# Two attentions and two local-attention stacks on one core: the first weights of a stack fetched and split in the stage ahead, and ScalarE's exponentials of the first attention placed ahead of its side work

## What was changed

1. The loads of a stack's first weights and scales, their rounding on ScalarE, their low parts on GpSimd and the four rotary tables on VectorE are taken out of the stack's start and put into the last group of attention A (for S0) and the last pair of attention B (for S1), at fixed units. Buffers that are still in use there (those of parity 1) and those that the early weights lie over (parity 0) trade places in SBUF.
2. Clearing `kT` and `V[1]` goes from VectorE, behind the norm, to GpSimd, behind the attention's last sum.
3. ScalarE's first splits of the stack's input wait for their own block of the norm, not for all four.
4. In attention A, ScalarE does both exponentials of the next unit before the side items of this one.

```diff
-        QH = [[sb(f"QH0{hh}", [128, S], F32R, mem) for hh in range(4)],
-              [sb(f"QH1{hh}", [128, S], F32R, mem) for hh in range(4)]]
+        QH = [QH0, [sb(f"QH1{hh}", [128, S], F32R, mem) for hh in range(4)]]
...
+        def sp_ahead(sp, call):
+            load_q(sp, 0)
+            load_k(sp, 0)
+            load_scales(sp, 0)
+            sp.wait_ge(s["w_lo_done"], START + third_of(call, 0, 1))
+            load_v(sp, 0)
...
+        def act_ahead(act, call, n):
+            if n == 18:
+                round_q(act, call, 0)
+                round_k(act, call, 0)
+            if n == 26:
+                round_v(act, call, 0)
...
                     if hi > 0 and lo == 0:
-                        act.wait_ge(s["stack_in"], START + NB * (call + 1) * 2)
+                        act.wait_ge(s["stack_in"], START + 2 * (NB * call + c // 4 + 1))
...
-            round_q(0)
-            round_k(0)
-            round_v(0)
             read_steps(act, call, step, 8)
...
+        def rest_of_third(pool, call, layer, nth, raw_w, i):
+            cols = slice(i * INNER, (i + 1) * INNER)
+            pool.wait_ge(s["w_hi_done"], START + third_of(call, layer, nth))
+            pool.tensor_tensor(w_lo[:, cols], raw_w[:, :], w_hi[:, cols].bitcast(F32), ALU.subtract)\
+                .then_inc(s["w_lo_done"], 1)
+
+        def pool_ahead(pool, call, n):
+            if n == 19:
+                rest_of_third(pool, call, 0, 1, w_raw[0], 0)
+            if n == 21:
+                rest_of_third(pool, call, 0, 2, w_raw[1], 1)
+            if n == 27:
+                rest_of_third(pool, call, 0, 3, w_raw[0], 2)
+
+        def pool_clear(pool):
+            pool.memset(kT[:, :, :], 0.0)
+            pool.memset(V[1][:, :], 0.0).then_inc(s["stack_out"], 1)
...
-            rest_of_third(0, 1, w_raw[0], 0)
-            rest_of_third(0, 2, w_raw[1], 1)
-            rest_of_third(0, 3, w_raw[0], 2)
...
+        def dve_ahead(dve, call):
+            dve.wait_ge(s["scales_in"], START + 96 * ((DEPTH + 1) * call + 1))
+            for i, name in enumerate(names_of):
+                dve.tensor_tensor(rot[i]..., const(name)..., qk_scales[:, i:i + 1, :]..., ALU.mult)\
+                   .then_inc(s["tables_done"], 1)
...
# attention A, ScalarE
             for at, (g, n) in enumerate(A_ALL):
                 qb, k = A_UNITS[n]
-                c0 = max(0, 128 * (k - 4 * qb))
-                for half in range(2):
-                    act.wait_ge(s["a_s"], START + 2 * at + half + 1)
-                    if at >= 2:
-                        act.wait_ge(s["a_pv"], START + at - 1)
-                    act.activation(Pa[(2 * at + half) % 4]..., slot[half]..., ACT.Exp).then_inc(s["a_exp"], 1)
-                    if half:
-                        if k == 0 and at:
-                            take_output(NB * g + qb - 1)
-                        if turn_beside(g, n) is not None:
-                            act_turn(act, turn_beside(g, n))
+                if k == 0 and at:
+                    take_output(NB * g + qb - 1)
+                if at + 1 < len(A_ALL):
+                    exponential(at + 1, 0)
+                    exponential(at + 1, 1)
+                for place in range(4):
+                    if place == 2 and turn_beside(g, n) is not None:
+                        act_turn(act, turn_beside(g, n))
                     if g + 1 < A_GROUPS:
-                        for place in ((0,), (1, 2, 3))[half]:
-                            for j in items_beside(n, place):
-                                act_item(act, g + 1, j)
+                        for j in items_beside(n, place):
+                            act_item(act, g + 1, j)
+                if g == A_GROUPS - 1 and "S0" in stages:
+                    act_ahead(act, 0, n)
...
# attention B, last pair: GpSimd behind the sum of unit n, VectorE at unit 20, ScalarE behind unit n
+                    if p == PAIRS - 1 and "S1" in stages:
+                        pool_ahead(pool, 1, n)
...
# the norm into a stack, VectorE
-            dve.memset(kT[:, :, :], 0.0)
-            dve.memset(V[1][:, :], 0.0).then_inc(s["stack_out"], 1)
```

More of the change, by code:

```diff
@@ L132, in build @@
         mem = ExitStack()
+        QH0 = [sb(f"QH0{hh}", [128, S], F32R, mem) for hh in range(4)]
+        KT0 = sb("KT0", [128, S], F32R, mem)
+        V40 = sb("V40", [128, NCH, 4, 32], F32, mem)
         x_nat = sb("x_nat", [128, NCH, D], F32, mem)
@@ L142, in build @@
         scaled = sb("scaled", [128, 2, 1024], F32, mem)
-        QH = [[sb(f"QH0{hh}", [128, S], F32R, mem) for hh in range(4)],
-              [sb(f"QH1{hh}", [128, S], F32R, mem) for hh in range(4)]]
+        QH = [QH0, [sb(f"QH1{hh}", [128, S], F32R, mem) for hh in range(4)]]
         Q4 = sb("Q4", [128, 2, 512], F32R, mem)
-        KT = [sb(f"KT{i}", [128, S], F32R, mem) for i in range(2)]
-        V4 = [sb(f"V4{i}", [128, NCH, 4, 32], F32, mem) for i in range(2)]
+        KT = [KT0, sb("KT1", [128, S], F32R, mem)]
+        V4 = [V40, sb("V41", [128, NCH, 4, 32], F32, mem)]
         part_max = sb("part_max", [128, NCH, 4, 4], F32, mem)
@@ L160, in build @@
         mem = ExitStack()
+        QA0 = [sb(f"QA0{h}", [128, S], F32R, mem) for h in range(2)]
+        QB0 = [sb(f"QB0{h}", [66, S], F32R, mem) for h in range(2)]
+        KA0 = sb("KA0", [128, S], F32R, mem)
+        KB0 = sb("KB0", [66, S], F32R, mem)
+        Vb0 = sb("Vb0", [128, NCH, 64], F32, mem)
         b_wq = sb("b_wq", [128, INNER], F32, mem)
@@ L170, in build @@
         b_rstd = sb("b_rstd", [128, 8 * NB], F32, mem)
[L173 to L177, removed]
+        QA = [QA0, [sb(f"QA1{h}", [128, S], F32R, mem) for h in range(2)]]
+        QB = [QB0, [sb(f"QB1{h}", [66, S], F32R, mem) for h in range(2)]]
+        KA = [KA0, sb("KA1", [128, S], F32R, mem)]
+        KB = [KB0, sb("KB1", [66, S], F32R, mem)]
+        Vb = [Vb0, sb("Vb1", [128, NCH, 64], F32, mem)]
         b_pmax = sb("b_pmax", [128, 32, 4], F32, mem)
@@ L192, in build @@
         w_lo = sb("w_lo", [128, 3 * INNER], F32R, mem)
+        qk_scales = sb("qk_scales", [128, 4, DH], F32, mem)
+        rot = [sb(f"rot{i}", [128, NCH * DH], F32, mem) for i in range(4)]
         Wo = sb("Wo", [128, 8, D], F32, mem)
@@ L197, in build @@
         ffn_cols = sb("ffn_cols", [128, 3], F32, mem)
-        qk_scales = sb("qk_scales", [128, 4, DH], F32, mem)
-        rot = [sb(f"rot{i}", [128, NCH * DH], F32, mem) for i in range(4)]
         x_hi = [sb(f"x_hi{i}", [128, 128], F32R, mem) for i in range(4)]
@@ L389, in third_of @@
             return 3 * (DEPTH * call + layer) + i
-        def sp_stack(sp, call):
[L392 to L412, removed]
@@ new lines, in load_q, with load_k, load_v @@
+        def load_q(sp, layer):
+            sp.dma_start(w_raw[0][:, :], A["Wqkv"][bass.ds(layer, 1), :, 0:INNER].rearrange("a p n -> p (a n)"))\
+              .then_inc(s["wqv_raw_in"], 16)
+        def load_k(sp, layer):
+            sp.dma_start(w_raw[1][:, :], A["Wqkv"][bass.ds(layer, 1), :, INNER:2 * INNER]
+                         .rearrange("a p n -> p (a n)")).then_inc(s["wk_raw_in"], 16)
+        def load_v(sp, layer):
+            sp.dma_start(w_raw[0][:, :], A["Wqkv"][bass.ds(layer, 1), :, 2 * INNER:3 * INNER]
+                         .rearrange("a p n -> p (a n)")).then_inc(s["wqv_raw_in"], 16)
@@ new lines, in load_scales @@
+        def load_scales(sp, layer):
+            for j, name in enumerate(("q_scale", "k_scale")):
+                row = A[name][bass.ds(layer, 1), :].rearrange("a n -> (a n)")
+                sp.dma_start(qk_scales[:, 2 * j, :], row.partition_broadcast(128))\
+                  .then_inc(s["scales_in"], 16)
+                for x in range(2):
+                    sp.dma_start(qk_scales[:, 2 * j + 1, 32 * x:32 * x + 32],
+                                 row[32 - 32 * x:64 - 32 * x].partition_broadcast(128))\
+                      .then_inc(s["scales_in"], 16)
@@ L461, in layer @@
                     sp.wait_ge(s["w_lo_done"], START + t + 3)
-                    load_q(following)
+                    load_q(sp, following)
                 for c in range(NCH):
@@ L465, in layer @@
                         sp.wait_ge(s["w_lo_done"], START + t + 4)
-                        load_v(following)
+                        load_v(sp, following)
                         if after is not None:
                             sp.wait_ge(s["w_lo_done"], START + t + 5)
-                            load_k(after)
+                            load_k(sp, after)
                     if c == 2 and not first:
@@ L474, in layer @@
                         sp.wait_ge(s["tables_done"], START + TABLES * call + 4 + 16 * L)
-                        load_scales(0 if following is None else following)
+                        load_scales(sp, 0 if following is None else following)
                     if c == 6 and not first:
@@ L494, in layer @@
                     window_values(g, c)
-            load_q(0)
-            load_k(0)
```

(85 more changed lines are left out.)

## What the kernel has to compute

```python
x = x + attn_a(_layernorm(x), w_qkv, w_out)        # 16 heads of 8, causal, 2048 x 2048
x = x + stack(_layernorm(x), ...)                  # S0
x = x + attn_b(_layernorm(x), ...)                 # 16 query heads of 64 in 4 groups of keys, 2048 x 2048
x = x + stack(_layernorm(x), ...)                  # S1, the same weights as S0

def stack(x):
    for i in range(6):
        # qkv = shift_tokens(x) @ Wqkv[i], Wqkv[i] is 128 x 3072; q, k: l2norm, times q_scale / k_scale,
        # rotary with cos, sin and a scale by position; attention in windows of 32 with one look back
        x = attn_layer(shift_tokens(x), Wqkv[i], q_scale[i], k_scale[i], Wo[i]) + x
        x = ffn_layer(shift_tokens(x), ln_g[i], ln_b[i], W1[i], b1[i], W2[i], b2[i]) + x
    return x
```

## The kernel as it stood

| what | value |
|---|---|
| time, median of 3 runs | 6340.26 us (6337.4 to 6353.97) |
| the profiled execution's own time | 6351.3 us |
| its span | 6349.5 us |
| busy share of the span: TensorE, VectorE, ScalarE, GpSimd | 90%, 73%, 53%, 68% |
| attention A, about | 0 to 844 us |
| stack S0 with its norm, starts about | 845 us |
| attention B, last unit done about | 4472 us |
| stack S1's norm starts about | 4486 us |

### One profiled run, no edit

How to read it: one execution, slowest core, us unless ns; L and a number is a source line. 1 busy time by engine, 2 the same in 40 slices (tenths; PEclk the granted TensorE clock), 3 DMA queues, 4 the chain that set the end, 5 groups by cost and what they waited for, 6 DMA issues and landing times. The chain is left out here.

```text
span 6349.5 us, 177383 instructions
## 1 busy us (share of the span) xinstructions
PE 5684.6 (90%) x76063; PEld 3936.3 (62%) x76063; DVE 4622.9 (73%) x6115; ACT 3391.7 (53%) x4021; POOL 4324.0 (68%) x2122
## 2 busy tenths in 40 slices
PE   7888978898989988889999999999688988889888
PEld 4444447676767776665555655554476776767675
DVE  6455448989989998675556565552588998888896
ACT  1444546666666666434444444434366666666664
POOL 2000048888888888427777777779688888888884
PEclk7889989999999999989999999999799999999999
DMA  0000012222222222100000000000122222222221
GB/s 25 1 2 1 2 45 63 76 63 73 69 68 74 69 70 63 47 1 1 1 1 1 1 1 1 1 1 1 51 63 70 66 76 66 72 67 68 61 69 48
DMA packets 188208, 253.46 MB, mean 40 GB/s; under 512 B 60828, under 2 KB 81816, under 8 KB 187288
## 3 DMA queue, kind: packets, MB, share of 16 engines
q1 hardware_dynamic: 187416, 242.03, 14.7%
HBM read 38.98 MB, written 1.57 MB: 6 GB/s over the span
## 5 line engine op out<-in xcount | busy, mean ns | idle before, releaser
L2092 POOL TENSOR_TENSOR XB<-XB,Pb 128x1024 f32<-128x1024 f32 x448 | 1070.6, 2390 | 338.6 <-ACT Pb L2052 297.5
L906 POOL TENSOR_TENSOR sin_qk<-raw_qk,rot 128x512 f32<-128x512 f32 x768 | 1001.1, 1325 | 11.5 <-ACT raw_qk L868 11.4
L922 POOL TENSOR_TENSOR rot_out<-rot_out,sin_qk 128x1024 f32<-128x1024 f32 x192 | 624.1, 3250 | 412.5 <-DVE rot_out L980 410.8
L2102 DVE TENSOR_REDUCE b_pmax<-slot 128x1 f32<-128x512 f32 x1024 | 653.4, 683 | 324.3 <-PE slot L1839 322.9
L2052 ACT ACTIVATE Pb<-slot 128x1024 f32<-128x1024 f32 x512 | 502.6, 1024 | 702.2 <-PE slot L1950 647.9
L939 POOL TENSOR_TENSOR inv_norm<-norm2c,minus_half 128x16 f32<-128x16 f32 x192 | 682.1, 3553 | 37.2 <-DVE norm2c L1081 23.0
L528 PE MATMUL slot<-w_hi,x_hi 128*128 128x512 f32 x1152 | 556.4, 483 | 120.1 <-DVE rot_out L980 63.4
L931 POOL TENSOR_TENSOR inv_norm<-norm2c,minus_half 128x16 f32<-128x16 f32 x192 | 558.8, 2911 | 55.3 <-DVE norm2c L1028 54.4
L786 ACT ACTIVATE V<-slot 128x1024 f32<-128x1024 f32 x192 | 196.6, 1024 | 598.2 <-PE slot L530 598.2
L1962 PE MATMUL slot<-Pb,Vb 128*64 128x512 f32 x2048 | 496.0, 605 | 1.1 <-ACT Pb L2052 1.1
L984 DVE TENSOR_TENSOR rot_out<-rot_out,inv_norm 128x1024 f32<-128x1024 f32 x384 | 479.5, 1249 | 5.9 <-POOL inv_norm L931 5.2
(11 more groups left out here) (213 smaller groups left out, 13361.7 us busy)
## 6 DMA issues: line engine op xcount, KB each, us to landing
VW<-V SPq DMA_DIRECT2D x1152, 128.0 KB, 2.4
VW<-V SPq DMA_DIRECT2D x768, 64.0 KB, 2.1
w_raw<-in_Wqkv SPq DMA_DIRECT2D x36, 512.0 KB, 3.7
Wo<-in_Wo SPq DMA_DIRECT2D x12, 512.0 KB, 4.4
W<-in_W SPq DMA_DIRECT2D x12, 341.0 KB, 3.2
consts<-in_shape_constants SPq DMA_DIRECT2D x1, 2436.5 KB, 9.2
QH<-rows_dram SPq DMA_DIRECT2D x128, 2.0 KB
QB<-rows_dram SPq DMA_DIRECT2D x128, 2.0 KB
```

The costliest lines, as they stand in the source:

```text
L906: ins = pool.tensor_tensor(dst[:, :, x, :], src[:, :, 1 - x, :], tab, ALU.mult)
L922: pool.tensor_tensor(rot_out[0][:, :], rot_out[0][:, :], rot_sin[0], ALU.add)\
L2092: pool.tensor_tensor(b_sum[:, window % 2, :], Pb[:, (at - 1) % B_RING, :] if k == 1 else b_sum[:, window % 2, :], Pb[:, at % B_RING, :], A ...
L2102: dve.tensor_reduce(b_pmax[:, n // 2, u:u + 1], o[:, 512 * x:512 * x + 512], AX.X, ALU.max)\
```

## On the chip

Run time went down by 1.2%.

| | before | after |
|---|---|---|
| time, median | 6342.69 us (4 runs, 6337.4 to 6353.97) | 6266.25 us (4 runs, 6263.7 to 6270.85) |
| ratio | | 0.9878, 95% interval 0.9861 to 0.9895 |
| span of the profiled execution | 6349.5 us | 6262.0 us |

What follows compares the result with a forecast made beforehand. The prediction took the two stack starts to be bound by GpSimd's low parts of the weights, a chain apart from the data. Its terms, 38 - 2 - 7 + 24 = 53 us, took 6340 to 6287 us, range 6262 to 6312 us.

Steps and rivals of the forecast that it cites:

- the order in attention A: Attention A: with the next exponentials ahead, TensorE's first wait nearly goes; 24 us of 37.6 gained, part returning as key waits.
- the stack starts: Starts of S0 and S1: weights, tables and clearing done earlier save about 19 us each, 38 us in all.
- Work taken into attention A's last group: Attention A's last group: GpSimd has nothing else to do, ScalarE's and VectorE's shares are small; costs 2 us.
- Work taken into attention B's last pair: Attention B's last pair: GpSimd is the limit, so three subtractions at 2.4 us each come out almost whole; 7 us given back.
- The rival: Attention A: postponed side projections delay split keys and row maxima, lower clock costs some 65 us; 6376 us, slower chance 0.02.

## Review

### Why the prediction was right, and where two terms were off

The kernel went from 6342.7 to 6266.3 us, ratio 0.9878; the prediction was 6287 us with 6262 to 6312 us as its range, so the direction and the range held, the range by 4 us. The gain was 76 us where 53 were summed, and one term makes the difference, the order in attention A. With the terms as measured, 35 us at the stack starts, less 1.4 and 10 us for the work moved, plus 50 us for the order, the sum is 74 us.

**The main cause of the gain: ScalarE's exponentials ahead of the side work in attention A.** With the old order put back alone the kernel took 6315.9 us, so the order is worth 49.7 us of the 76.4; in the kernel before, made alone, it brought 52.6 us. The early weights and tables, with the clearing on GpSimd and the waits by block, are worth the rest: 24 us beside the old order (6340.3 to 6315.9 us), 21 us beside the new one (6287.7 to 6266.3 us).

**The stack starts, put at 19 us each: nearly right.** The way from the attention's last addition to the first projection fell by 18.7 us for S0 and 16.7 us for S1. The wait itself, from the norm's last output to the first projection, fell from 19.6 and 19.8 us to 0.7 at both. At S1 the norm ahead of it took 19.3 us instead of 16.9: TensorE's granted clock in it was 0.67 instead of 0.88 (17.04 us of busy time for its matmuls instead of 12.89). In six traces the seven norms into a stack with a clock of 0.79 to 0.90 took 16.3 to 17.0 us, the five with 0.67 to 0.70 took 19.3 to 19.7 us. The long ones were S1's in the four kernels with the rest of the change, the one with all of S1's early work undone among them, and S0's in the kernel with the new order alone. So S1's early work does not make it; what does stays open.

**Work taken into attention A's last group, put at 2 us: about right, it is 1.4.** GpSimd stood idle there. With the new order the stretch took 93.7 us with this work and 92.3 us without; with the old order it took 94.9 and 93.5 us.

**Work taken into attention B's last pair, put at 7 us: mis-sized, it is 10.** GpSimd sets the time there, as the prediction said, and the three subtractions come out nearly whole: with them there but not the tables, the stretch from S0's close to attention B's last addition took 1815.4 us, against 1809.4 us with all of S1's early work undone, 6.0 us more. What was missed is VectorE's tables beside it, a cost that no wait shows: while the four rotary tables ran, GpSimd's operations took 3.3 us instead of 2.4, and the tables 2.8 us each instead of 1.2. The kernel with the old order put back has the same durations there to 0.02 us. With the tables alone taken out of that pair GpSimd's operations were back at 2.4 us, and the stretch was 3.7 us shorter (1815.4 against 1819.1 us). The Trainium skill has the rule that bears on this, on its page "SBUF — State Buffer", section "Who interferes with whom": a VectorE instruction with two SBUF inputs contends with a GpSimd instruction that reads SBUF. The tables are such instructions (`consts` times `qk_scales`), and the traces agree.

**The order in attention A, put at 24 us: the term most mis-sized; it measured 50.** The mechanism was right. TensorE's wait for the exponential behind a side projection's rounding and scaling, 46.2 us in the first three groups (42.0 and 4.2 for the two halves of the buffers), went to nothing, and the wait for the split keys rose from 15.5 to 31.8 us, as expected, since the split now stands behind two exponentials. With the small waits that leaves 28.0 us less idle time. The prediction counted 24 of the 37.6 us that it had read in a window of 160 to 640 us, which ends inside the third group. The sum ended there. The 28.0 and the 17.2 us make the three groups 45.2 us shorter than before; against the kernel with the old order put back they are 49.3 us shorter, 27.9 us of it idle time. The order also made the fourth group 1.2 us shorter (93.5 to 92.3 us, made alone). Together that is 46 to 50 us, where the medians say 50 and 53 us. What lies ahead of the first exponential is not the order's: it started at 162.5 us before and at 156.7 us after, but at 156.8, 158.6 and 161.5 us in three more kernels with the new order, and at 161.6 us with the old one put back. That start differs from trace to trace, and no run tells why.

That the clock goes with the order is shown by the runs: with the old order put back the second group ran 193.73 us at PEclk 0.91, as before (193.80 us, 0.91), and with the new order made alone it ran 178.13 us at 0.95, as after (178.15 us, 0.95). In four traces with the new order the second group took 178.1 to 180.4 us. How a wait and the clock hang together at one place is less plain. Here is one such place, a projection of queries and keys beside the second group, before and after. First the timeline of PE before, then its windows:

```profile
440.89 1.13 PE L1338 MATMUL slot<-normed,wq_rows 128*128 128x512 f32 x2 [0.78 <-DVE part_max L1531]
441.85 1.80 PE L1338 MATMUL slot<-normed,wk_rows 128*128 128x512 f32 x2
447.13 2.13 PE L1378 MATMUL slot<-QH,KT 128*128 128x512 f32 x4 [3.48 <-ACT XA L1501]
```

```profile
435.00:441.00 6.00, 5.13 (x31) 2.74 (x30) 4.22 (x7) 0.00 (x0) 0.00 (x0) 1.00 0.00 1
441.00:447.00 6.00, 2.65 (x4) 0.60 (x4) 0.00 (x0) 3.28 (x5) 0.00 (x0) 0.58 0.00 0
447.00:451.00 4.00, 3.87 (x16) 1.50 (x20) 0.00 (x0) 2.93 (x4) 0.00 (x0) 0.50 0.00 0
```

And the windows of after around the same projection, which starts at 413.05 us there:

```profile
405.00:411.00 6.00, 5.92 (x34) 2.52 (x32) 4.65 (x7) 3.63 (x4) 0.00 (x0) 1.00 0.03 7
411.00:417.00 6.00, 5.22 (x38) 2.93 (x40) 0.95 (x2) 1.90 (x3) 0.00 (x0) 1.00 0.00 0
417.00:421.00 4.00, 1.67 (x36) 1.30 (x26) 2.35 (x4) 2.38 (x3) 1.00 (x2) 1.00 0.00 0
```

Before, ScalarE had rounding and scaling to do ahead of the exponential, TensorE stood for 3.48 us, and the granted clock was 0.58 over those 6 us and 0.50, the 1.2 GHz level, in the next 4 us. After, TensorE was busy for 5.22 of the 6 us around the projection and not for 2.65; the idle time came behind it (1.67 us busy of 4), and the clock stayed at the 2.4 GHz level. But this wait did not bring on this fall: the key projection already ran slow (1.80 us for two matmuls, the query projection 1.13 us) before the wait began. So it stays open what triggers a single fall, and no run changed the clock without changing the waits. The Trainium skill, page "TensorE: Matmul & The Clock Gate", section "What's actually happening", says that activity is what releases the lower clock. The groups agree with it: 28 us less idle time went with PEclk of 0.93 to 0.95 instead of 0.91 to 0.92.

**The rival, a slower kernel by way of late split keys and more time at the lower clock: did not happen.** Its price, 65 us, was worked out from no row. The wait for the keys did double, but TensorE's idle time in the three groups fell from 88.0 to 60.0 us in all, and the clock rose. The longest single wait stayed about as long (3.5 us before, 3.7 us after).

**Not due to the change:** stack S0, 11.5 us shorter in the trace after. In six traced executions it took 1785.7 to 1797.7 us, with 1785.7 us in the kernel with the new order alone, whose stack is that of before, and stack S1 1799.4 to 1812.4 us. The 11.5 us are as much as the difference between the traces (87.5 us) and the medians (76.4 us).

### What to carry to other kernels

On an engine that works in order, put the operation that another engine will need next ahead of side work that only a later step needs, even if the side work becomes late by it; look first at what the side work's own consumer has to spare, as part of the gain comes back there. Where TensorE's granted clock is below full in a stretch, expect more back than the length of a wait that is taken away, and say so in the range: here 28 us less idle time came with 17 to 21 us less busy time for the same matmuls. Work moved out of a stage's start into the end of the one ahead is nearly free only where the engine that takes it is idle: in attention A it cost 1.4 us, in attention B, with GpSimd 95% busy, it gave back 10 us of the 16 gained, over a third of that through an engine that had time to spare but slowed the busy one.

### What the runs showed of the hardware

- VectorE and GpSimd, each with float32 operations of two SBUF inputs on 128x1024 elements, ran side by side in attention B. There VectorE took 2.8 us each (11.24 us for four; the first 1.4 us, the others 3.4 us) and GpSimd 3.3 us; apart they took 1.2 and 2.4 us. In those 11.24 us VectorE did what takes it 4.6 us alone, and GpSimd did three operations that take it 7.2 us alone and began a fourth: next to nothing of the two overlapped. A second kernel, with the old order of attention A, gave the same durations. At the stack's start, with S1's early work undone, two of the four tables ran beside GpSimd's subtractions and took 2.8 and 3.4 us, the other two 1.2 us.
- With the same order of the work, stretches of attention A often ran alike in different kernels (second group 193.80 and 193.73 us with the old order; 178.15 and 178.13 us in two kernels with the new), but not always: the first group took 201.0 us at 0.91 and 205.1 us at 0.88 in the old order, and in the new one the second took 180.4 us at 0.93 in the kernel with S1's tables back at that stack's start. TensorE's idle time in the first three groups was the same to 0.4 us within each order; it is the busy time, by the clock, that differs.
